# Third block of a four-block transformer kernel: its small loads in the feed-forward stage before it, its clearings on GpSimd, its mean over groups in the values stage

### Which function is being tuned?

```python
def _L1_attn_ref(x, qkv_w, qkv_b, rq_w, rq_b, rkv_w, rkv_b, rout_w, rout_b, out_w, out_b, gl_w, gr_w):
    q, k, v = jnp.split(x @ qkv_w + qkv_b, 3, axis=-1)      # 16 heads of 8
    local = _local_attention(heads(q), heads(k), heads(v))  # the last 128 positions of each token
    pooled = x.reshape(B, nlat, chunk, D).mean(axis=2)      # 64 groups of 16 tokens in each sequence
    rq = (x @ rq_w + rq_b)                                  # 4 heads of 8
    rk, rv = jnp.split(pooled @ rkv_w + rkv_b, 2, axis=-1)
    # softmax attention of rq over the groups that lie before the token's own: lat_out
    remote = lat_out @ rout_w + rout_b
    gate = jax.nn.sigmoid(local @ gl_w + remote_h @ gr_w)
    mixed = gate * local + (1.0 - gate) * remote_h
    return mixed @ out_w + out_b
```

### What does the change do?

All loads of the third block but one (the masks `bits`) move to the stage of n4, into tiles that are allocated before it, and the two loads of the stage over groups go with them; SyncE waits there for all of them. The waits for them in the n5 stage and in the stage over groups go. The two clearings of the n5 stage move from VectorE to GpSimd, in the same stage. The mean over groups moves to the head of VectorE's list in the values stage. The squares of n5's norm are written into H, which has been added to X by then, in place of a tile of their own.

```diff
-        def layer_norm(..., then=None):
+        def layer_norm(..., then=None, squares=None):
...
-                sq = sb(f"{tag}_sq", [P, T], stack=st)
+                sq = squares if squares is not None else sb(f"{tag}_sq", [P, T], stack=st)
...
-        def local_attention(tag, K, QM, VM, MT, masks, minus, ident2, halves, scale, result, bias, acc):
+        def local_attention(tag, K, QM, VM, MT, masks, minus, ident2, halves, scale, result, bias, acc, ahead):
...
+                        ahead(dve, pooled)
                         dve.wait_ge(cleared, 1)
                         for n in range(NT):
...
                 if not more:
                     VM = sb("G_V", [P, NT, 4 * (P + GH)], stack=gst)
                     MT = sb("G_MT", [P, NB, SEQ + P], BF16, stack=gst)
+                    wqkv = sb("G_wqkv", [P, 3 * P], stack=gst)
...
+                    pool_t = sb("G_pool", [P, NB, 2, LAT], stack=gst)
+                    def g_weights():
+                        parts = [(wqkv[:], a["L1_attn_qkv_w"]), (wrq[:], a["L1_attn_rq_w"]), (wrkv[:], a["L1_attn_rkv_w"]),
...
+                        for t, n in ((left, "gl_w"), (right, "gr_w")):
+                            for h in range(16):
+                                parts.append((t[h * 8:(h + 1) * 8, :], a[f"L1_attn_{n}"]))
+                        parts += [(lbits[:].bitcast(U16), a["c_lbits"]), (own[:], a["c_lown"].rearrange("p (o n) -> p o n", o=2))]
+                        return parts
...
                         if more:
                             issue(sp, drawn, table_parts(l + 1))
                             sp.wait_ge(loaded, issue(sp, loaded, window_weights(l + 1)))
+                        else:
+                            sp.wait_ge(loaded, issue(sp, loaded, g_weights()))
...
-                parts = weights() + [(bits[:].bitcast(U16), a["c_bits"])]
-                LOADED = 16 * len(parts)
                 def fetch(sp):
-                    for d, s in parts:
-                        sp.dma_start(d, s).then_inc(loaded, 16)
-                    sp.wait_ge(loaded, LOADED)
+                    sp.dma_start(bits[:].bitcast(U16), a["c_bits"]).then_inc(loaded, 16)
+                    sp.wait_ge(loaded, 16)
+
+                def pads(pool):
+                    pool.memset(KM[:, :, :, 0:P], 0.0)
+                    pool.memset(QM[:, :, T:T + P], 0.0)
                 def multiply(pe, ready, distribute):
-                    pe.wait_ge(loaded, LOADED)
...
                 def combine(dve, scale):
                     scale(2)
                     scale(3)
-                    dve.memset(KM[:, :, :, 0:P], 0.0)
-                    dve.memset(QM[:, :, T:T + P], 0.0)
-                    dve.wait_ge(loaded, LOADED)
...
                 def activate(act, finish):
-                    act.wait_ge(loaded, LOADED)
...
-                layer_norm("n5", X, XL, add=H, then=Stage(g, fetch, None, multiply, activate, combine))
+                layer_norm("n5", X, XL, add=H, squares=H, then=Stage(g, fetch, pads, multiply, activate, combine))
+
+                def average(dve, pooled):
+                    step = chain(dve, pooled)
+                    y = XL[:, :].rearrange("p (b l o) -> p b l o", b=NB, o=POOL)
+                    step(dve.tensor_reduce(pool_t[:, :, 0, :], y, AX, ALU.add))
+                    step(dve.tensor_scalar(pool_t[:, :, 0, :], pool_t[:, :, 0, :], 1.0 / POOL, None, ALU.mult))
+                    dve.tensor_copy(pool_t[:, :, 1, :], pool_t[:, :, 0, :]).then_inc(pooled, 1)
...
                 @block.vector
                 def _(dve):
-                    step = chain(dve, pooled)
-                    y = XL[:, :].rearrange("p (b l o) -> p b l o", b=NB, o=POOL)
-                    step(dve.tensor_reduce(pool_t[:, :, 0, :], y, AX, ALU.add))
-                    step(dve.tensor_scalar(pool_t[:, :, 0, :], pool_t[:, :, 0, :], 1.0 / POOL, None, ALU.mult))
-                    dve.tensor_copy(pool_t[:, :, 1, :], pool_t[:, :, 0, :]).then_inc(pooled, 1)
                     dve.wait_ge(proj, 1)
...
-                    dve.wait_ge(loaded, 32)
                     dve.wait_ge(proj, 2)
...
-                    pe.wait_ge(pooled, 3)
...
-                    pe.wait_ge(loaded, 32)
                     pe.wait_ge(valued, 1)
```

More of the change, by code:

```diff
@@ L132, in build, with layer_norm @@
         Stage = namedtuple("Stage", "flags fetch side multiply activate combine")
-        def layer_norm(tag, src, dst, gain=None, bias=None, loads=None, shift=False, add=None, shifted=None, then=None):
+        def layer_norm(tag, src, dst, gain=None, bias=None, loads=None, shift=False, add=None, shifted=None, then=None, squares=None):
             g = loaded, moved, centred, squared, held, var_rdy, std_rdy, inv, spread, scaled, normed = sems(
@@ L727, in local_maxima @@
                 clear(g)
-        def local_attention(tag, K, QM, VM, MT, masks, minus, ident2, halves, scale, result, bias, acc):
+        def local_attention(tag, K, QM, VM, MT, masks, minus, ident2, halves, scale, result, bias, acc, ahead):
             NG = 2 * NT
             NP = 2
-            g = scored, exped, mixed, cleared, added, parted, joined, swapped, biased, inverted, normed = sems(
-                "local", "scored exped mixed cleared added parted joined swapped biased inverted normed")
+            g = scored, exped, mixed, cleared, added, parted, joined, swapped, biased, inverted, normed, pooled = sems(
+                "local", "scored exped mixed cleared added parted joined swapped biased inverted normed pooled")
             with ExitStack() as st:
@@ L1116, in build @@
         gst = ctx.enter_context(ExitStack())
+        G_LD = 32
         with ExitStack() as st:
@@ L1284, in build @@
                     MT = sb("G_MT", [P, NB, SEQ + P], BF16, stack=gst)
+                    wqkv = sb("G_wqkv", [P, 3 * P], stack=gst)
+                    wrq = sb("G_wrq", [P, G_LD], stack=gst)
+                    wrkv = sb("G_wrkv", [P, 2 * G_LD], stack=gst)
+                    wrout = sb("G_wrout", [P, P], stack=gst)
+                    wout = sb("G_wout", [P, P], stack=gst)
+                    bqkv = sb("G_bqkv", [P, 3], stack=gst)
+                    brq = sb("G_brq", [P, 1], stack=gst)
@@ new lines, in build @@
+                    brkv = sb("G_brkv", [P, 2], stack=gst)
+                    brout, bout, left, right = (sb(f"G_c{n}", [P, 1], stack=gst) for n in range(4))
+                    rows = sb("G_rows", [P, 8], stack=gst)
+                    same = sb("G_same", [P, P], stack=gst)
+                    GL = sb("G_GL", [P, P], stack=gst)
+                    GR = sb("G_GR", [P, P], stack=gst)
+                    LO = sb("G_LO4", [P, CH], stack=gst)
+                    lbits = sb("G_lbits", [P, P + TPS * 2 * LAT + 2 * P], BF16, stack=gst)
@@ new lines, in build @@
+                    own = sb("G_lown", [P, 2, G_LD], stack=gst)
+                    pool_t = sb("G_pool", [P, NB, 2, LAT], stack=gst)
+                    def g_weights():
+                        parts = [(wqkv[:], a["L1_attn_qkv_w"]), (wrq[:], a["L1_attn_rq_w"]), (wrkv[:], a["L1_attn_rkv_w"]),
+                                 (wout[:], a["L1_attn_out_w"]), (rows[:], a["c_rows"]), (same[:], a["c_same"]),
+                                 (bqkv[:], a["L1_attn_qkv_b"].rearrange("(j p) -> p j", p=P)),
+                                 (brout[:], a["L1_attn_rout_b"].rearrange("(p o) -> p o", o=1)),
+                                 (bout[:], a["L1_attn_out_b"].rearrange("(p o) -> p o", o=1))]
+                        for c in range(NCH):
+                            r = slice(G_LD * c, G_LD * c + G_LD)
+                            parts += [(wrout[r, :], a["L1_attn_rout_w"]), (brq[r, :], a["L1_attn_rq_b"].rearrange("(p o) -> p o", o=1)),
+                                      (brkv[r, :], a["L1_attn_rkv_b"].rearrange("(j p) -> p j", p=G_LD))]
+                        for t, n in ((left, "gl_w"), (right, "gr_w")):
[3 more added lines that the diff above has]
+                        return parts
@@ L1384, in build @@
         LD = LH * DH
+        LT = H
         with ExitStack() as st:
[L1386 to L1415, removed]
             with ExitStack() as sa:
@@ L1469, in combine @@
                         last.then_inc(masked, 1)
-                    dve.tensor_scalar(GL[:], same[:], gl[:, 0:1], None, ALU.mult)
-                    dve.tensor_scalar(GR[:], same[:], gr[:, 0:1], None, ALU.mult)
+                    dve.tensor_scalar(GL[:], same[:], left[:, 0:1], None, ALU.mult)
+                    dve.tensor_scalar(GR[:], same[:], right[:, 0:1], None, ALU.mult)
                 def activate(act, finish):
-                    act.wait_ge(loaded, LOADED)
                     for c in range(NCH):
@@ L1497, in build @@
                 local_attention("G2", KN, QM, VM, MT, bits[:, at[2]:at[3]].rearrange("p (v e n) -> p v e n", v=2, e=2),
```

(9 more changed lines are left out.)

### Where does the old version spend its time?

One profiled execution on the slowest core, in us unless ns is written; L12 is line 12 of the kernel. 1 busy time (PEld: TensorE's weight loads), 2 busy tenths in 40 slices (PEclk: granted clock), 3 DMA queues, 4 the chain that ended last, 5 costly groups with the idle time before them and its releaser, 6 DMA issues. The chain is left out here.

```text
span 1331.3 us, 29020 instructions
## 1 busy us (share of the span) xinstructions
PE 1142.0 (86%) x11396; PEld 689.1 (52%) x11396; DVE 884.6 (66%) x1512; ACT 592.0 (44%) x1392; POOL 423.8 (32%) x374
## 2 busy tenths in 40 slices
PE   7899899899897869998868989576996799984997
PEld 5577645577543448554447754333663354432343
DVE  3777546777457848435967634486566589999687
ACT  2565445665335659334659633301662355520100
POOL 0466301566107955214974420023342000000000
PEclk9899999999999979999988999788996899985999
DMA  3100000200002200011210000000000011100011
GB/s 78 68 7 2 4 9 16 74 1 2 1 1 63 58 18 3 26 42 40 63 36 3 2 1 13 12 4 4 4 5 14 13 20 18 20 9 0 13 30 45
DMA packets 52711, 28.05 MB, mean 21 GB/s; under 512 B 35458, under 2 KB 46188, under 8 KB 52204
## 3 DMA queue, kind: packets, MB, share of 16 engines
q1 hardware_dynamic: 52588, 26.33, 8.0%
HBM read 17.13 MB, written 1.05 MB: 14 GB/s over the span
## 5 line engine op out<-in xcount | busy, mean ns | idle before, releaser
L337 POOL TENSOR_TENSOR A_pr<-A_pr,A_rs 128x1024 f32<-128x1024 f32 x64 | 121.1, 1894 | 66.8 <-DVE A_rs L401 65.6
L391 DVE TENSOR_REDUCE A_mx<-psb 128x1 f32<-128x1024 f32 x64 | 77.8, 1215 | 21.2 <-PE psb L350 21.0
L434 ACT ACTIVATE A_pr<-psb,A_nm 128x1024 f32<-128x1024 f32 x64 | 71.5, 1117 | 22.2 <-DVE A_nm L395 22.0
L1162 POOL TENSOR_TENSOR F_raw<-F_raw,F_rc 128x1024 f32<-128x1024 f32 x32 | 75.6, 2362 | 16.2 <-DVE F_raw L1227 15.6
L361 PE MATMUL psb<-ident,A_pr 128*128 128x128 f32 x512 | 71.6, 284 | 3.1 <-POOL A_pr L337 3.1
L1888 ACT ACTIVATE M_hall<-psb,M_bu 128x512 f32<-128x512 f32 x64 | 44.0, 687 | 61.2 <-PE psb L1830 61.2
L361 PEld LDWEIGHTS psb<-ident,A_pr 128*128 128x128 f32 x512 | 56.2, 144 | 26.0 <-POOL A_pr L337 15.2
L2079 PE MATMUL psb<-M_hb,M_wd 128*128 128x512 f32 x128 | 68.2, 615 | 0.0
L1192 PE MATMUL psb<-ident,F_raw 128*128 128x128 f32 x256 | 37.9, 295 | 34.7 <-POOL F_raw L1165 34.7
L1830 PE MATMUL psb<-XL,M_wu 128*128 128x512 f32 x128 | 65.6, 594 | 0.5 <-ACT M_ST L1897 0.5
L1833 PE MATMUL psb<-XL,M_wg 128*128 128x512 f32 x128 | 65.7, 594 | 0.3 <-DVE M_hall L1937 0.3
(11 more groups left out here) (344 smaller groups left out, 2925.0 us busy)
## 6 DMA issues: line engine op xcount, KB each, us to landing
F_VS<-F_V SPq DMA_DIRECT2D x62, 128.0 KB, 2.3
F_raw<-in_c_xpos_dram SPq DMA_DIRECT2D x3, 1024.0 KB, 4.7
F_wqkv<-in_L_ffn_wqkv_dram SPq DMA_DIRECT2D x3, 768.0 KB, 7.3
A_w<-in_L_attn_w_dram SPq DMA_DIRECT2D x4, 256.0 KB, 3.6
M_wu<-in_L_ffn_Wup_dram SPq DMA_DIRECT2D x16, 64.0 KB, 2.1
M_wg<-in_L_ffn_Wgate_dram SPq DMA_DIRECT2D x16, 64.0 KB, 2.2
M_wd<-in_L_ffn_Wdown_dram SPq DMA_DIRECT2D x16, 64.0 KB, 1.8
M_sel<-in_c_select_dram SPq DMA_DIRECT2D x16, 64.0 KB, 1.9
```

Source lines behind the costliest of these rows:

```text
L337: pool.tensor_tensor(p, p, rs[:, u % 2:u % 2 + 1].broadcast_to([P, SEQ]), ALU.mult).then_inc(scaled, 1)
L391: dve.tensor_reduce(mx[:, u % 2:u % 2 + 1], sview(u), AX, ALU.max).then_inc(maxed, 1)
L434: act.activation(pr[:, u % NP, :], sview(u), ACT.Exp, bias=nm[:, u % 2:u % 2 + 1], scale=scale, accum_out=su[:, u % 2:u % 2 + 1]).then_inc ...
L1162: pool.tensor_tensor(rs[:, o, :], rs[:, o, :], rc[:, o, :], ALU.add).then_inc(unit, 1)
```

### What were the times without the change?

| what | value |
|---|---|
| time, median of 3 runs (lowest to highest) | 1331.57 (1329.58 to 1331.58) |
| profiled execution: time, span | 1333.07, 1331.3 |
| TensorE, VectorE, ScalarE, GpSimd busy | 1142.0, 884.6, 592.0, 423.8 |
| stage of n4: first TensorE work, start of VectorE's last operation | 774.00, 822.81 (0.75 long) |
| stage of n5: first load issued, VectorE's last operation starts | 823.83, 867.30 (0.28 long) |
| n5: chunk 0 scaled by VectorE | 832.59, 0.69 long |
| n5: last load issued (bits), TensorE's wait that it ended | 844.79, 13.52 |
| n5: spread of chunk 3 starts (8 passes) | 852.83, 1.05 long |
| values stage: first TensorE work; VectorE has no work from, to beyond | 925.38; 925.09, 936.0 |

### What happened to the run time?

The kernel now needs 1.5% less time.

The changed kernel takes 1312.38 us (median of 4, 1312.03 to 1316.41), the kernel before 1331.57 (median of 4, 1329.58 to 1337.38). The ratio is 0.9851, 95% interval 0.9825 to 0.9877: faster by 1.5%. The profiled execution after took 1312.41, its span is 1310.6.

The account below looks back on a forecast made before the run. Where the change acts, the prediction took the kernel to be bound by its own loads. It summed 17.1 us in n5 and 0.9 in the stage over groups to 18.0, forecasting 1313.5 us, range 1310.8 to 1316.0.

Parts of the forecast that it names:

- The wait goes: In the n5 stage, the first product can follow the spread at once, without TensorE's wait for the loads: 13.5 us.
- The slow restart behind the wait goes: In n5, the two first products and spreads of chunks 2 and 3 take 3.8 us instead of 6.0: gain 2.2.
- VectorE's two clearings, between its last scaling and its first masked copy, lie on the path: In n5, 1.4 us of clearings on a full VectorE count whole; on GpSimd nobody waits for them.
- In the stage over groups TensorE's wait for the mean goes: In the stage over groups, TensorE's 0.93 us wait for the mean behind its four products goes.
- The mean, 2.7 us long, is free in the values stage: The mean, 2.7 us, lands in the values stage where VectorE is empty from 925.09 to beyond 936: free.
- The moved loads, about 25 us of them, delay nobody in the feed-forward: Some 55 loads of 0.4 us each need about 25 us and end well inside the stage from 774.0 to 823.6.
- At the lower end of the range the next stage, the maxima of the local scores, loses its slow start too: In the stage after n5, a gain that also shortens its slow start would give the range's lower end, 1310.8 us.

### Why was the prediction right?

The main cause is the wait for the loads in the n5 stage, the norm and projections at the head of the third block. Before, 54 loads were issued there one by one, and TensorE stood 13.52 us until the last had landed; after, it does not stand at all, and the stage is 17.53 us shorter (44.00 to 26.47). With the loads and their waits put back alone the stage took 41.95 us again. The kernel went from 1331.57 to 1312.38 us; the forecast was 1313.5, from a gain of 18.0: 17.1 in the n5 stage and 0.9 in the stage over groups. The steps of that sum:

- **The wait goes: 13.5 us.** Right. The first product starts 10.30 us after the stage begins, and started 23.98 us after it before. With the loads put back alone the wait came back with 13.20 us. A kernel that left the loads in the stage and waited only for the three that the projections need had a stage of 26.47 us, the same as the whole change. The loads need not have moved: the wait for all of them was the cost.
- **The slow restart behind the wait goes: 2.2 us.** Right. While TensorE stood, its granted clock fell to 0.50, the 1.2 GHz level. The first two products with the spreads of chunks 2 and 3 (the products that write the reciprocal deviations of a chunk for VectorE to scale with) took 6.02 us behind the wait at a mean clock of 0.61, and take 3.67 now at 1.00, the 2.4 GHz level. With the loads put back and TensorE kept busy by products that nobody reads, the same stretch took 3.76 us at 1.00, against 5.77 without them: 2.0 us are the clock's. The Trainium skill, TensorE: Matmul & The Clock Gate, part 1, says that the throttled state is the default and activity releases it. These traces agree in so far as the clock fell while TensorE stood, rose again behind the first products, and stayed at 1.00 where TensorE was kept busy.
- **VectorE's two clearings, between its last scaling and its first masked copy, lie on the path: 1.4 us.** Right. With the loads alone moved, and the clearings left to VectorE, the stage was 1.50 us longer than with the whole change (27.97 against 26.47). VectorE has no gap between the first masked copy and the stage's end, so each of its operations there counts whole. On GpSimd the larger of the two takes 0.95 us beside the norm and no one waits for it.
- **In the stage over groups TensorE's wait for the mean goes: 0.9 us.** Right in kind, a little small. That stage reaches its first score 1.21 us earlier (5.05 to 3.84). The 0.93 us in the bracket counted from the modelled end of the four products ahead; free of the wait, the product with the mean starts 1.68 us after the first of those four and no longer 2.86, so it overlaps their tail.
- **The mean, 2.7 us long, is free in the values stage (the local attention).** Right that it is free, though it takes 3.91 us there (903.89 to 907.80), for a reason told in the last section. VectorE is through with it at 907.80 and waits 7.10 us more for TensorE. The stage, from its first product to the first of the stage over groups, took 87.6 us with the mean in it, and 87.1 before and 88.1 with the loads alone moved, without it.
- **The moved loads, about 25 us of them, delay nobody in the feed-forward.** Right. They had landed some 25 us after the stage began (772.6 to 798.1) and 22.8 us before it ended. That stage took 48.33 us with the moved loads in one execution and 49.83 in another, 49.85 without them in the kernel before and 48.33 when all but two were put back. The two lengths occur with and without the loads.
- **At the lower end of the range the next stage, the maxima of the local scores, loses its slow start too.** It did not. In the first 12 us of that stage the mean granted clock was 0.79 before and 0.86 after, and the stage took 57.5 and 56.5 us, inside the 56.3 to 58.9 us that the traces of the six kernels show.

The n5 stage comes out of these parts: 13.68 us up to the first product, 2.35 in the stretch behind it and 1.50 for the clearings are its 17.53. The squares of the norm, now written into H, cost and gain nothing that shows: the spread of chunk 1 starts 9.33 us after the stage's first TensorE row before and after.

The two changed stages together give 17.53 + 1.21 = 18.74 us. The medians differ by 19.19; the 0.45 left over is well inside the scatter of the runs and is put down to nothing. The profiled executions differ by 20.7. Of that, 2.92 had come about before the n5 stage began; the maxima are 1.07 shorter, the values stage 0.56 longer and all that follows the first score over groups 1.47 longer. No run ties any of these four to a part of the change; stages that no kernel here changes differ by as much from one execution to the next.

What the totals alone cannot show: that the clock part and the two small parts are real was read from stage lengths, in one trace of each kernel. Executions of one kernel lay up to 9.5 us apart (1325.37 to 1334.87), more than any of these parts.

### What carries over to other kernels?

A wait for "all loads" lasts until the last one has been issued and has landed, and many small loads are dear in issue, not in bytes: the 54 loads held one queue for 21.3 us, and 32 of them, of less than 0.1 KB each, took 10.8 us of that. Split the wait, or issue earlier; here both gave the same stage. The Trainium skill, DMA: Bandwidth & Descriptors, "Rules for kernel authors", says to issue a load early and wait on its semaphore late, which is what the run with the split wait bears out. And count the slower clock behind an idle time of TensorE as well: 2 us on top of 13 here.

### What did the runs show of the hardware that was not expected?

- A VectorE operation was stretched by a GpSimd memset. The scaling of the mean (TENSOR_SCALAR, 128x128 from SBUF to SBUF) took 0.23 us before and when the loads alone were moved, and 1.33 in the values stage, where it began at 906.21 during GpSimd's 3.51 us memset and ended at 907.54, just behind the memset's end at 907.45. It took 1.33 in each of the four kernels that make the mean there. The reduction ahead of it, beside the same memset, took 2.29 as ever. It cost nothing, since VectorE was idle behind it. The Trainium skill, SBUF — State Buffer, "Who interferes with whom", says that GpSimd shares an exclusively locked pair of ports with VectorE, that TENSOR_SCALAR can need it and TENSOR_REDUCE on trn2 never does; both rows agree.
- At the start of an execution TensorE's passes can take almost twice as long while the granted clock of the profile shows 1.00. In the first 34 us of the profiled execution with TensorE kept busy in the n5 stage, the eight passes of a spread took 2.05 us, and 1.14 in that with the loads put back; both windows show 1.00. That one start cost about 7 us (the next stage began at 33.31 instead of 26.15). Over the six profiled executions that stage began between 24.68 and 33.31. It is one source of the scatter, and no kernel here changes what comes before it.
